# Attention loop: transposes issued ahead of the mixing on TensorE, and one copy issued after the third maximum on VectorE

**Profiler page.** The page is one execution under the profiler, slowest core; times in us unless marked ns, Lnnn a source line. Parts: engine busy times, 40 slices in busy tenths (PEclk is TensorE's granted clock), DMA queues, the critical chain, the costliest instruction groups (busy, mean ns, idle before and its releaser), DMA issues. The chain is left out here.

```text
span 1663.5 us, 42010 instructions
## 1 busy us (share of the span) xinstructions
PE 1424.0 (86%) x15026; PEld 971.5 (58%) x15026; DVE 1275.6 (77%) x3368; ACT 1020.7 (61%) x2563; POOL 678.6 (41%) x939
## 2 busy tenths in 40 slices
PE   4288887888895799999999999999999976889990
PEld 2177887777652355555555555555555555568870
DVE  7999999998798556666766666666667667858886
ACT  5688888884233266666666666666666653347660
POOL 6799999993054242222111122212012011472445
PEclk9589998999797899999999999999999985989995
DMA  3500000000000111111111111111111000138952
GB/s 77 146 1 1 0 0 0 0 0 13 2 1 19 18 30 32 32 30 31 29 23 29 32 32 32 30 30 24 26 31 30 8 8 9 62 107 241 256 153 91
DMA packets 150494, 71.35 MB, mean 43 GB/s; under 512 B 95266, under 2 KB 135732, under 8 KB 150324
## 3 DMA queue, kind: packets, MB, share of 16 engines
q1 hardware_dynamic: 143476, 60.42, 16.6%
q0 software_dynamic: 4096, 8.40, 1.6%
q10 hardware_dynamic: 2752, 0.26, 0.1%
HBM read 38.11 MB, written 18.35 MB: 34 GB/s over the span
## 5 line engine op out<-in xcount | busy, mean ns | idle before, releaser
L1608 DVE TENSOR_REDUCE ntop<-score 128x1 f32<-128x512 f32 x512 | 318.2, 684 | 253.9 <-PE score L1487 253.9
L1565 ACT ACTIVATE prob<-score,ntop 128x512 f32<-128x512 f32 x512 | 317.7, 687 | 270.9 <-DVE ntop L1608 270.9
L1523 PE MATMUL turned<-ident,prob 128*128 128x128 f32 x2048 | 268.6, 280 | 1.4 <-DVE probT L1549 1.4
L1487 PE MATMUL score<-ks,qs 64*128 64x512 f32 x1024 | 257.8, 622 | 0.0
L673 PE MATMUL py<-hist,diagC 128*128 128x128 f32 x2048 | 255.5, 292 | 0.0
L673 PEld LDWEIGHTS py<-hist,diagC 128*128 128x128 f32 x2048 | 255.2, 209 | 0.0
L1523 PEld LDWEIGHTS turned<-ident,prob 128*128 128x128 f32 x2048 | 219.0, 141 | 49.5 <-issue 27.4
L1212 POOL TENSOR_TENSOR qr<-rel_q,own_shift 128x256 f32<-128x256 f32 x62 | 36.5, 619 | 404.0 <-PE score L1487 380.2
L1549 ACT COPY probT<-turned 128x512 f32<-128x512 f32 x384 | 198.4, 594 | 1.2 <-PE turned L1523 1.2
L1487 PEld LDWEIGHTS score<-ks,qs 64*128 64x128 f32 x1024 | 89.0, 187 | 169.5 <-issue 169.5
L614 POOL TENSOR_TENSOR xb<-xc,Bm 128x384 f32<-128x384 f32 x210 | 179.0, 855 | 0.0
(11 more groups left out here) (322 smaller groups left out, 1937.9 us busy)
## 6 DMA issues: line engine op xcount, KB each, us to landing
w<-in_ew SPq DMA_DIRECT2D x46, 320.0 KB, 3.6
tb<-in_table SPq DMA_DIRECT2D x64, 127.1 KB
sorted_h<-nought SPq DMA_DIRECT2D x2, 2944.0 KB, 16.9
xs<-sorted_h SPq DMA_DIRECT2D x46, 128.0 KB, 4.1
sorted_y<-ysb SPq DMA_DIRECT2D x46, 128.0 KB, 3.7
ks<-k_sb SPq DMA_DIRECT2D x32, 128.0 KB
key_q<-q_sb SPq DMA_DIRECT2D x248, 8.0 KB
rel_q<-q_sb SPq DMA_DIRECT2D x248, 8.0 KB
```

The costliest lines, as they stand in the source:

```text
L1487: mm(score_ps[r][:, :], qs[p][rows, r % 2, g, :, :, :].rearrange("p w b v -> p (w b v)"), ks[p][rows, :], start=False, stop=True).then_inc ...
L1523: last = nc.tensor.transpose(turned_ps[BANK[e]][:, j * P:(j + 1) * P], prob[G % 2][e][:, j * P:(j + 1) * P], ident[:, :])
L1565: nc.scalar.activation(prob[G % 2][e][:, :], score_ps[r][:, :], ACT.Exp, bias=ntop[:, G % 2, e:e + 1]).then_inc(prob_ready, 1)
L1608: v.tensor_reduce(ntop[:, G % 2, e:e + 1], score_ps[r][:, :], AX.X, ALU.max, negate=True)\
```

**Timings so far.**

| what | value |
|---|---|
| time, median of 3 | 1663.97 us (1663.62 to 1664.14) |
| the profiled execution: its time, its span | 1665.27 us, 1663.5 us |
| TensorE busy | 1424.0 us, 86% of the span |
| VectorE busy | 1275.6 us, 77% |
| ScalarE busy | 1020.7 us, 61% |
| maxima (L1608, VectorE) | 512, mean 684 ns |
| exponentials (L1565, ScalarE) | 512, mean 687 ns |
| transposes (L1523, TensorE) | 2048, 268.6 us busy |
| copies of transposed tiles (L1549, ScalarE) | 384, mean 594 ns |

**Computes.**

```python
def _L1_attn_ref(x, wq, bq, wk, bk, wv, bv, wo, bo, rpe_table):
    ...
    scores = jnp.einsum('bhqd,bhkd->bhqk', q, k) * scale
    table = rpe_table[:, :2 * s - 1]
    rel = jnp.einsum('bhqd,hrd->bhqr', q, table)
    idx = jnp.arange(s)[:, None] - jnp.arange(s)[None, :] + (s - 1)
    rpe_scores = jnp.take_along_axis(rel, ..., axis=-1)
    attn = jax.nn.softmax(scores + rpe_scores, axis=-1)
    ctx = jnp.einsum('bhqk,bhkd->bhqd', attn, v)
    ...
```

**Modification.** On TensorE, `turn` of the group one back is issued ahead of `mix` of the group three back, in the loop and at its end. On VectorE, the copy of the first transposed tile is issued after the third maximum of the group instead of after the fourth, and ahead of the last take after the loop. ScalarE's order is as it was.

```diff
             def pair(i):
                 for G in range(GROUPS):
                     score(i, G)
+                    if before(i, G - 1):
+                        turn(i, G - 1)
                     if before(i, G - 3):
                         mix(i, G - 3)
-                    if before(i, G - 1):
-                        turn(i, G - 1)
...
             done = HEADS // 2
+            turn(done, -1)
             mix(done, -3)
-            turn(done, -1)
             mix(done, -2)
             mix(done, -1)
...
                         v.tensor_reduce(ntop[:, G % 2, e:e + 1], score_ps[r][:, :], AX.X, ALU.max, negate=True)\
                          .then_inc(top_ready, 1)
-                    if before(i, G - 1):
-                        places(i, G - 1)
+                        if e == 2 and before(i, G - 1):
+                            places(i, G - 1)
...
+            places(HEADS // 2, -1)
             take(HEADS // 2, -4)
-            places(HEADS // 2, -1)
             invert(HEADS // 2, -4)
```

**Effect.** Slower: a run takes 3.0% more time than it did.

The changed kernel takes 1714.19 us (median of 4 runs, 1712.78 to 1715.0) against 1663.99 us before (median of 4). The ratio is 1.0304, with a 95% interval from 1.0292 to 1.0317: 50.2 us slower. The profiled execution of the changed kernel took 1712.78 us with a span of 1711.1 us.

A forecast was written before the change was run, and what follows sets the result against it. The prediction took TensorE to bound the attention loop: 127 x 0.40 us = 51 us on top of 1664 us gave 1715 us. It stated 1714 us, with an 80% range of 1698 to 1723 us.

The forecast's parts named there:

- The stage is bound by TensorE, so a delay there is paid in full: Attention loop: TensorE is busy for all of each 100 us, so any delay to its queue is paid 127 times.
- The copy moves by one maximum, the transposes by the whole mixing: Per group: transposes start 1.00 us earlier, VectorE's copy only 0.60 us earlier, and the last four weight loads follow the copy.
- The size, 0.40 us a group: Loop, per group: the next score starts at 1342.28 instead of 1341.88, 0.40 us later; over 127 groups 51 us.
- The wait was in the kernel before: Transposes before the change: the last four weight loads start 0.05 us after VectorE's copy ended, since they reuse its bank.
- strongest way to the other side: Transposes: the 0.15 us weight-load gap closes with the new order, winning 19 us, 1645 us; chance of over 0.2% faster 0.05.
- The fourth exponential comes in time: End of the group: fourth maximum ends near 1341.3, its exponential near 1342.1, in time for the score at 1342.28.
- Take, reciprocal and ScalarE's copies cost nothing: VectorE's take and reciprocal and ScalarE's three copies come later, each with over 1 us to spare; no cost.

**Why the prediction was right.**

**Main cause.** Counted from the group's first maximum, the change starts the transposes 0.99 us sooner (0.72 us after it, where it was 1.71) and VectorE's copy of the first transposed tile only 0.60 us sooner (1.81 against 2.41). The fourth tile's transposes, which reuse that tile's bank, wait for the copy. TensorE is the bound of the loop, so the loss is paid in each of 127 groups. A group takes 6.41 us instead of 6.01: 0.40 x 127 = 51 us worked out, 50.2 us measured (1714.19 against 1663.99 us).

**The stage is bound by TensorE, so a delay there is paid in full.** Right. It was busy for all of 100 us at a granted clock of 1.00 before, and for 95.3 us at the same clock after; what is missing is the wait for the copy.

**The copy moves by one maximum, the transposes by the whole mixing.** Right. The prediction let the transposes start 1.00 us sooner and the copy 0.60, and had the last four weight loads wait for the copy, as the fourth tile (its "fourth head row") reuses the bank. The copy started 1.09 us after the transposes (forecast 1.10), and the last four weight loads 1.82 us after them (forecast 1.84), 0.05 us after the copy's end. Three runs move this wait and the time follows. With the copy left behind the fourth maximum, at 1.69 us, a group took 7.01 us and the kernel 1788.8 us. With a copy of half the length it took 6.15 us a group and 1685.4 us. With the fourth tile's transposes moved behind the mixing, where the copy is long over, it took 6.05 us a group and 1669.6 us. In the last of these VectorE's new order and three quarters of TensorE's are still there, and it is 5.7 us slower than the kernel before (1663.84 us on its chip), which leaves that much at most for all other causes.

**The size, 0.40 us a group.** Right as a sum, and that it meets the measured time within 1 us is in part luck. The prediction put all of it into the transposes. There it was 0.38 us (2.41 against 2.03 us from their first weight load to the next step); the other 0.02 us came from the score, to which the prediction gave nothing.

**The wait was in the kernel before.** Right. The prediction took a gap of 0.15 us in the weight loads as a wait for the copy. With the copy halved in the kernel before, the gap closed and the time fell to 1649.5 us, 14.3 us less (the full 0.15 us would have been 19). The prediction's strongest way to the other side, 1645 us, was that this gap would close by the new order. It closed when the copy ended sooner against the transposes, and the change does the reverse.

**The fourth exponential comes in time.** Right. The prediction left it about 0.2 us ahead of the next score, and it ended 0.31 us ahead. When it was made late the price was high: with VectorE's new order alone it ended 0.68 us after the score's start, and the kernel took 1743.5 us. With the copy after the second maximum it ended 0.29 us after it, and the kernel took 1698.1 us, although the transposes waited no longer than in the kernel before. So none of the three places tried for the copy under TensorE's new order is good: after the fourth or the third maximum it holds up the transposes, after the second it holds up the scores.

**Take, reciprocal and ScalarE's copies cost nothing.** Right as far as the trace shows. VectorE now idles 1.18 us for the mixing ahead of each take, and still has 1.73 us of idle time between the take and the next maximum (1.67 behind a reciprocal). ScalarE's copies end 1.89 us ahead of the next exponential.

| kernel | copy starts after the transposes, us | fourth exponential ends, against the next score's start | group, us | time, us |
|---|---|---|---|---|
| before | 0.70 | 0.54 before | 6.01 | 1663.99 |
| the change | 1.09 | 0.31 before | 6.41 | 1714.19 |
| TensorE's order alone | 1.69 | 1.51 before | 7.01 | 1788.81 |
| VectorE's order alone | 0.70 | 0.68 after | 6.66 | 1743.47 |
| copy after the second maximum | 0.70 | 0.29 after | 6.26 | 1698.09 |
| the change, half the copy | 1.09 | 0.32 before | 6.15 | 1685.44 |
| fourth tile's transposes behind the mixing | 1.09 | 0.05 after | 6.05 | 1669.56 |
| before, half the copy | 0.69 | 0.40 before | 5.88 | 1649.5 |

Each time is the 1664 us of before plus 127 times the difference of the groups, within 5 us. The 1788.81 us are a single run. What makes the score 0.02 us longer than before stays open; it is 2.5 us in all. That it follows the mixing is not enough as a reason: with only the fourth tile's transposes moved behind the mixing, the score follows transposes again and still takes 1.09 us, though there its last exponential is 0.05 us late.

The Trainium skill's page "Perfetto Trace Analysis", section "Matmuls", advises that independent groups of matmuls rotate through different banks, so that emptying one overlaps the next group's matmuls. The traces agree: the copy of the first tile's bank runs while the second and third tile are transposed into the others. They also show what is left when four tiles rotate through three banks. The copy of 0.68 us has to fit between 0.70 us, when the first tile is transposed, and about 1.3 us, when twelve of the sixteen weight loads (1.29 us) are done. It does not fit even at its earliest: the wait is 0.14 us in the kernel before and 0.52 us in the changed kernel (2.03 and 2.41 us against 1.89 us without it).

**What to carry to other kernels.**

When an instruction is moved ahead in one engine's queue, measure how far the thing it waits for moves too: here 1.00 against 0.60 us, and the difference is the loss. With fewer buffers than tiles, the first tile's copy has a start (its data is ready) and a deadline (its buffer is wanted again), and anything that stands in front of it in its queue counts against both. A bound engine shown as fully busy can still be waiting: a break in its weight loads just after another engine's instruction ends tells more than its busy share.

**What the runs showed of the hardware.**

The score's 32-row matmuls of the four tiles run beside one another and not in turn. The 32 of them take 1.07 us to the next step when all tiles are ready, at a mean of 603 ns each. When the fourth tile alone came late, its eight took 0.99 us from their first weight load to the next step. So a late tile delayed the score by nearly all of its lateness: with VectorE's new order alone 0.65 us a group were paid for 0.68 us, and with the copy after the second maximum 0.25 us for 0.29 us. The expectation for VectorE's new order alone, 1662 to 1667 us, had the fourth tile due 0.8 us after the score's start, as if its quarter of the 1.07 us came last. It is due after 0.08 us (1.07 - 0.99), and the expectation missed by nearly 80 us. The Trainium skill's page "TensorE: Matmul & The Clock Gate", section "The mechanism" of its part on packing small matmuls, states that matmuls at different tile positions of the array run at the same time; these rows agree.

The copy of the first tile starts 0.70 us after the first weight load of its four transposes where VectorE is idle for it, in two orders of the queues (VectorE's new order alone, and the copy after the second maximum). The group's transposes take 1.89 us from the first weight load to the next step without the wait for the copy, at a granted clock of 1.00 (measured with half the copy in the kernel before), so 0.14 of the 2.03 us before were a wait that no line of the page named.
